# Two of four top-8 rounds on the larger halves of split rows, with fillers and order laid anew

## The chip, the cores and the metric

The kernel runs on the eight cores of one Trainium2 chip. Each core computes four of the 32 sequences and no core talks to another. The time is the device time of the slowest core, in microseconds. TensorE (PE), VectorE (DVE), ScalarE (ACT), GpSimd (POOL) and SyncE (SP) each run their own instruction list in order and meet at semaphores.

## The reference

The input x is 32 x 128 x 128, that is 32 sequences of 128 tokens with 128 channels. Three blocks follow one another, each with a residual and a layer norm over the channels behind it.

1. A mixer: RMS norm, a causal convolution over four tokens, SiLU, a projection to a step size, values and a gate, rotation of the values, a decaying sum over the tokens in chunks of 32, a mix of the heads, the gate, and a projection.
2. Cross attention to a context with 16 heads of 8 channels. Of the 128 scores of a query only the 32 largest are kept, the others are set to minus infinity ahead of the softmax:

```python
scores = jnp.einsum('bhqe,bhke->bhqk', Q, K) / jnp.sqrt(E)
top_k = max(16, L // 4)                     # L = 128: 32
top_vals, top_idx = jax.lax.top_k(scores, top_k)
sparse = jnp.full_like(scores, -jnp.inf)
scores = sparse.at[bi, hi, qi, top_idx].set(top_vals)
A = jax.nn.softmax(scores, axis=-1)
```

3. A feed-forward block of 512 hidden channels with activations, weights and biases rounded to fixed point.

## The kernel before

**Units.** The attention of a core is cut into 32 units. Unit u holds two heads of one sequence, so eight units make a sequence. Its scores are a tile of 128 queries x 2 heads x 128 keys. TensorE makes them (`scores`), ScalarE copies them to `sc_sb` (`scores_copy`, eight slots), and VectorE finds the 32 largest of each row in four rounds (`top_round`, L828 to L867; step `top.n` is round n % 4 of unit n // 4). A round is a MAX8 for each of the two heads (the eight largest of a row) and, in all rounds but the last, a MATCH_REPLACE8 for each that writes the row anew to `rest` with these eight overwritten. That one is recorded as a short MATCH_VALUE_LOAD and the MATCH_REPLACE8 itself.

**Behind the rounds.** POOL subtracts the 32nd largest from the scores (`gaps`, L768) and the largest from the scores (`falls`, L778), TensorE turns both (`turn_gaps`, `weigh`), ScalarE takes the sign of the gap and its square (`signs`), TensorE sums them to a rank (`rank`), ScalarE makes the bar from it (`barred`), TensorE adds the bar (`bar_rest`), ScalarE takes the exponential (`exps`), TensorE multiplies by the values (`times_v`). The last unit is finished otherwise: its `rest` marks the kept scores, and VectorE masks and scales (`probs_last`, L990).

**Mixer and feed-forward.** The mixer runs in three groups: sequence 0, sequence 1, sequences 2 and 3. Group 0 runs ahead of all rounds, mostly on VectorE. Groups 1 and 2 run beside the rounds on ACT, POOL and PE; VectorE gives them four scans each (`cum`, `chunk_cum`, `state`, `carry_cum`, L930). Unit 8 needs group 1, unit 16 needs group 2. The output part (attention projection, norm, feed-forward, norm, store) runs in the groups sequences 0 and 1, sequence 2, sequence 3.

**The order.** One list, `ORDER` (L110 to L186), names all steps of all engines. Each engine walks through it and issues the steps it has a part in, so the list sets the order within each engine and nothing else; the engines wait for each other at semaphores.

**Fillers.** TensorE also runs matmuls of which nothing is used. `warm.n` (L1466) and `idle.n` (L1476) multiply a tile of halves by itself into unused columns: `WARM` counts 72 of them, `IDLE` 56. `pad.n` (L1482) adds products of a zero tile to the open sum in `ps_probsT`, 25 in all, and each `weigh` (L1705) opens its sum with one more such product, 31 in all.

## Time and profile before

| | |
|---|---|
| Runs | 137.49, 137.38 and 136.01 us, median 137.38 |
| Span of the profiled execution, slowest core | 135.6 us (cores from 134.0 to 135.6) |
| Profiled execution's own time | not given apart; the two longer runs are 1.8 us above the span |
| PE busy | 119.6 us, 88% |
| VectorE busy | 117.2 us, 86% |
| ScalarE busy | 110.3 us, 81% |
| POOL busy | 87.9 us, 65% |
| DMA | 2.46 MB, nearly all in the first four of 40 slices |

The page also cuts the span into 40 slices of 3.4 us; a digit is the busy share in tenths, and PEclk is the granted TensorE clock in tenths of full speed.

```profile
PE   5799989989867999999689998899999888898990
DVE  5439498998999999999999999999999999993342
ACT  4268988998779689888998489979898999998651
POOL 7987357897799397997896348723848584450410
PEclk9999999999999999999998699999999999999998
```

A busy PE is not PE at its peak, since matmuls overlap and the fillers count as busy. Idle time of an engine matters only where another one waits for it. Two durations of one instruction have to be kept apart. The mean of a row runs from its start to its end; two instructions in a row overlap, so that one costs its engine less than its duration.

### The profile page before, as it was taken

What the parts mean: (1) busy time and instruction counts of PE and PEld (TensorE: products, weight loads), DVE (VectorE), ACT (ScalarE), POOL (GpSimd) and SP (SyncE); (2) the same over time, 40 slices, a digit from 0 to 9 for tenths busy, and PEclk for the clock granted to TensorE, in tenths of its full rate; (3) what the DMA queues carried; (4) which work ended last, traced back from release to release, by engine and by line L of the source; (5) the groups of instructions that cost most, each with busy time, mean ns of one, the idle gap of its engine ahead of it and who ended that gap; (6) DMA issues with size and microseconds to landing.
All of it is one profiled execution on the core that took longest, in us unless ns stands there. A gap on an engine that the chain in (4) does not pass through costs nothing.

```text
span 135.6 us, 3339 instructions; the slowest of 8 cores (134.0 to 135.6 us)
## 1 busy us (share of the span) xinstructions
PE 119.6 (88%) x847; PEld 93.2 (69%) x847; DVE 117.2 (86%) x696; ACT 110.3 (81%) x361; POOL 87.9 (65%) x180
## 2 busy tenths in 40 slices
PE   5799989989867999999689998899999888898990
PEld 3577667768654967887477876777768767767770
DVE  5439498998999999999999999999999999993342
ACT  4268988998779689888998489979898999998651
POOL 7987357897799397997896348723848584450410
PEclk9999999999999999999998699999999999999998
DMA  3892000000000000000000000000000000010001
GB/s 70 166 265 85 2 5 5 0 0 0 0 2 5 0 0 0 2 0 7 0 0 0 5 2 2 2 0 0 5 2 0 0 5 0 2 39 2 5 0 39
DMA packets 3069, 2.46 MB, mean 18 GB/s; under 512 B 229, under 2 KB 2794, under 8 KB 3050
## 3 DMA queue, kind: packets, MB, share of 16 engines
q1 hardware_dynamic: 2906, 2.18, 6.5%
q8 instruction: 7, 0.11, 0.3%
q14 instruction: 12, 0.10, 0.3%
q10 hardware_dynamic: 144, 0.07, 0.2%
HBM read 1.99 MB, written 0.26 MB: 17 GB/s over the span
## 4 chain that ended last, share of the span: by engine, by line
PE 40%; ACT 24%; POOL 15%; DVE 9%; issue 9%; ACTq 0%; POOLq 0%
PE ps_probsT L1464 12%; PE ps_rank L1464 6%; PE ps_scores L1464 6%; PE ps_ctx L1464 5%; DVE top L843 4%; DVE rest L863 3%; ACT qT L1047 3%; PE ps_rank L1702 3%; ACT barredT L1313 3%; PE ps_e L1464 3%; PE ps_d L1464 3%; ACT prT L1330 2%; POOL fall L784 2%; ACT signT L1304 2%; POOL convdiag L656 2%
## 5 line engine op out<-in xcount | busy, mean ns | idle before, releaser
L843 DVE MAX8 top<-rest 128x8 f32<-128x128 f32 x192 | 45.9, 282 | 0.0
L863 DVE MATCH_REPLACE8 rest<-top,rest 128x128 f32<-128x128 f32 x130 | 35.0, 278 | 0.0
L784 POOL TENSOR_TENSOR fall<-sc_sb,top 128x256 f32<-128x256 f32 x31 | 19.5, 631 | 8.6 <-PE ps_probsT L1464 7.2
L774 POOL TENSOR_TENSOR gap<-sc_sb,top 128x256 f32<-128x256 f32 x31 | 19.1, 616 | 5.2 <-DVE top L843 2.7
L1464 PE MATMUL ps_scores<-kmaskT,qT 128*128 128x256 f32 x62 | 20.1, 407 | 0.1
L1464 PE MATMUL ps_probsT<-ident_sb,fall 128*128 128x128 f32 x124 | 19.5, 281 | 0.0
L1313 ACT ACTIVATE barredT<-ps_rank,cst 128x256 bf16<-128x256 f32 x31 | 14.7, 474 | 3.9 <-PE ps_rank L1464 3.0
L1464 PEld LDWEIGHTS ps_probsT<-ident_sb,fall 128*128 128x128 f32 x124 | 16.9, 198 | 0.9 <-issue 0.5
L863 DVE MATCH_REPLACE8 rest<-top,sc_sb 128x128 f32<-128x128 f32 x64 | 17.2, 277 | 0.0
L1464 PEld LDWEIGHTS ps_ctx<-vaug,prT 128*128 128x128 f32 x120 | 15.4, 191 | 0.6 <-ACT prT L1330 0.2
L843 DVE MAX8 top<-sc_sb 128x8 f32<-128x128 f32 x64 | 15.1, 278 | 0.7 <-ACT sc_sb L1047 0.7
L1464 PE MATMUL ps_ctx<-vaug,prT 128*128 128x9 f32 x120 | 15.0, 244 | 0.0
L1464 PE MATMUL ps_probsT<-half,zeros 128*128 128x256 bf16 x56 | 12.4, 276 | 2.9 <-ACT prT L1330 2.1
L1330 ACT ACTIVATE prT<-ps_probsT 128x256 f32<-128x256 f32 x31 | 11.8, 380 | 3.7 <-PE ps_probsT L1464 3.5
L1306 ACT ACTIVATE nonzeroT<-signT 128x256 bf16<-128x256 bf16 x31 | 12.9, 417 | 1.0
L1702 PE MATMUL ps_rank<-ident_sb,gap 128*128 128x128 f32 x62 | 12.5, 284 | 1.3 <-ACT barredT L1313 1.2
L1047 ACT ACTIVATE sc_sb<-ps_scores 128x256 f32<-128x256 f32 x31 | 11.7, 377 | 1.6 <-PE ps_scores L1464 1.6
L1304 ACT ACTIVATE signT<-ps_rank 128x256 bf16<-128x256 f32 x31 | 11.9, 384 | 0.7 <-PE ps_rank L1702 0.7
L1464 PEld LDWEIGHTS ps_probsT<-half,zeros 128*128 128x128 bf16 x56 | 5.8, 105 | 7.4 <-issue 4.0
L1464 PEld LDWEIGHTS ps_scores<-kmaskT,qT 128*128 128x128 f32 x62 | 9.6, 195 | 1.4 <-issue 1.0
L863 DVE MATCH_VALUE_LOAD rest<-top,rest 128x8 f32 x130 | 10.3, 79 | 0.0
L1702 PEld LDWEIGHTS ps_rank<-ident_sb,gap 128*128 128x128 f32 x62 | 7.2, 145 | 3.8 <-issue 2.8
(334 smaller groups left out, 282.4 us busy)
## 6 DMA issues: line engine op xcount, KB each, us to landing
w_sb<-in_w SPq DMA_DIRECT2D x2, 256.0 KB
wts<-in_weights SPq DMA_DIRECT2D x2, 192.0 KB, 5.2
win_sb<-in_in_proj_w SPq DMA_DIRECT2D x1, 256.0 KB, 5.5
cst<-in_late SPq DMA_DIRECT2D x1, 204.5 KB, 5.5
x_sb<-in_x SPq DMA_DIRECT2D x1, 192.0 KB, 6.8
ctx_sb<-in_ctx SPq DMA_DIRECT2D x1, 192.0 KB, 7.1
out<-out_sb SPq DMA_DIRECT2D x1, 128.0 KB, 1.9
out<-out_sb SPq DMA_DIRECT2D x2, 64.0 KB, 1.6
```

Of the source, the lines that this page charges most:

```text
L656: st.done(g_.tensor_scalar(convdiag[:, j, :], ident, convw[:, j:j + 1], None, ALU.mult))
L774: g_.tensor_tensor(gap[:, u % MARKS, :, :], sc_sb[:, s, :, :], top[:, s, :, TOPK - 1:TOPK].broadcast_to([P, HG, S]), ALU.subtract)\
L784: g_.tensor_tensor(fall[:, u % MARKS, :, :], sc_sb[:, s, :, :], top[:, s, :, 0:1].broadcast_to([P, HG, S]), ALU.subtract)\
L843: ins = v.max(top[:, s, j, 8 * r:8 * r + 8], left(j))
L863: ins = v.match_replace(rest[:, u % RESTS, j, :], top[:, s, j, 8 * r:8 * r + 8], left(j), TAKEN)
L1047: return a.activation(out_, in_, ACT.Identity, bias=bias, scale=scale)
L1304: a.activation(signT[:, n, :], ps_rank[:, GAP_AT], ACT.Sign).then_inc(q["signs_made"], 1)
L1306: a.activation(nonzeroT[:, n, :], signT[:, n, :], ACT.Square).then_inc(q["nonzero_made"], 1)
L1313: a.activation(barredT[:, u % MARKS, :], ps_rank[:, RANK_AT], ACT.Relu, bias=rank_from)\
L1330: ins = a.activation(out_, in_, ACT.Exp, scale=SCALE)
L1464: return t.matmul(out_, lhsT, rhs, start=start, stop=stop)
L1702: ins = t.transpose(ps_rank[:, token(j)], gap[:, u % MARKS, j, :], ident)
```

## The change

1. For units 1 to 30 the 128 scores of a row are split in two halves of 64 and compared in pairs, key k with key k + 64. `highs` writes the larger of each pair to the first 64 columns of a new tile `split` (four slots), `lows` the smaller to the last 64. Both are tensor_tensor instructions of VectorE on two units at once (units 2 and 3, 4 and 5, and so on; 1 and 30 alone), so there are 14 wide pairs (128x256) and two narrow ones (128x128). Rounds 0 and 1 look only at the 64 larger ones, rounds 2 and 3 at all 128 columns. Rounds overwrite `split` in place. Units 0 and 31 stay as they were. (The 16 largest of the larger halves lie within the 32 largest of the row: above any of them are at most 15 larger ones and their 15 partners.)
2. The zero products are gone: `pad`, the opening product of `weigh`, and the tile `zeros`. `IDLE` is now 28 places with two matmuls each, 56 as before. `WARM` has the same counts; `warm.12` and `warm.13` now stand at the end of the list.
3. Single-operation tensor_scalars, on POOL and in steps that both POOL and VectorE may run, get a second operation that changes nothing, and `quantise` rounds first and limits then.
4. `lnv`, a small work tile, is taken per group. `weigh.0` loses its wait for the zeros.
5. `ORDER` is new throughout. Rounds of several units now interleave (`top.9 top.12 top.10`). Around unit 16 and at the end it reads as below. The feed-forward of sequence 2 (`x2.1` and on) used to start ahead of the last rounds and now starts behind them.

```diff
-IDLE = (9, 12, 5, 2, 6, 1, 3, 4, 1, 3, 3, 2, 5,)
-PAD = (9, 4, 2, 2, 2, 6,)
+HALF, BATCH = S // 2, 2
+IDLE = (2,) * 28
...
+    weigh.10 top.51 rank.11 x1.2 top.60 times_v.7 gaps.12 barred.11 top.61 residual.1 x1_turn.2 bar_rest.10
+    ctx_copy.0 turn_gaps.12 x1T_copy.2 top.57 falls.12 exps.10 project_q.2 signs.12 lows.14 times_v.8 top.54
+    weigh.11 q_copy.2 scores.16 top.58 bar_rest.11 rank.12 times_v.9 times_v.10 top.55 top.59 scores_copy.16 gaps.13
+    barred.12 top.62 scores.17 exps.11 gaps.14 turn_gaps.13 weigh.12 scores_copy.17 top.63 inverse.0 highs.16
+    scores.18 gaps.15 signs.13 lows.16 bar_rest.12 idle.14 top.64 rank.13 falls.13 scores_copy.18 exps.12 top.68
...
+    ctx_copy.3 last_exps.31 weigh.30 top.127 bar_rest.30 inverse.3 barred.30 normalise.3 sum_of_top.31 probs.31
+    on_turn.2 attn_residual.2 oT_copy.2 exps.30 attn_out.2 x2.1 probs_turn.31 probs_turn.32 times_v.30 clip_x2.1
+    exps.31 exps.32 times_v.31 x2_round.1 times_v.32 hidden_bias.1 xq_turn.1 attn_sum.2 xqT_copy.1 attn_rstd.2
+    hidden.1 idle.26 idle.27 h_round.1 x2.2 clip_x2.2 clip_hidden.1 xq_turn.2 warm.10 ffn_residual.1 xqT_copy.2
+    relu.1 hidden_bias.2 hidden.2 ffn_residual.2 clip_hidden.2 ffn_out.1 out_sum.1 out_mean.1 ffn_out.2 out_spread.1
+    warm.11 out_sum.2 out_rstd.1 out_rstd.2 out_offset.1 out.1 out.2 warm.12 warm.13
...
+        def split_in_two(u):
+            return 0 < u < UNITS - 1
+        def batch(u):
+            return range(u, min(BATCH * (u // BATCH + 1), UNITS - 1))
...
-                self.e.tensor_scalar(out_[:, c], in_[:, c], EXP_CEIL, None, ALU.min).then_inc(m[g].sem(ready), 1)
+                self.e.tensor_scalar(out_[:, c], in_[:, c], EXP_CEIL, 0.0, ALU.min, ALU.max).then_inc(m[g].sem(ready), 1)
...
-                st.done(g_.tensor_scalar(ident2[:, :], ident, 2.0, None, ALU.mult))
+                st.done(g_.tensor_scalar(ident2[:, :], ident, 2.0, 0.0, ALU.mult, ALU.add))
...
-                st.done(g_.tensor_scalar(t, src, 64.0, 127.0, ALU.mult, ALU.min))
+                st.done(g_.tensor_scalar(t, src, 64.0, MAGIC, ALU.mult, ALU.add))
                 st.wait()
-                st.done(g_.tensor_scalar(u, t, -128.0, MAGIC, ALU.max, ALU.add))
+                st.done(g_.tensor_scalar(u, t, MAGIC + 127.0, MAGIC - 128.0, ALU.min, ALU.max))
...
-                    g_.tensor_scalar(hu[part_], hr[part_], MAGIC + 127.0, None, ALU.min)\
+                    g_.tensor_scalar(hu[part_], hr[part_], MAGIC + 127.0, MAGIC - 128.0, ALU.min, ALU.max)\
...
                 if r == 0 and u > 0:
-                    v.wait_ge(q["scores_copied"], u)
+                    if split_in_two(u):
+                        v.wait_ge(q["highs_made"], u // BATCH + 1)
+                    else:
+                        v.wait_ge(q["scores_copied"], u)
+                if r == ROUNDS // 2 and split_in_two(u):
+                    v.wait_ge(q["lows_made"], u // BATCH + 1)
 
                 def left(j):
-                    return rest[:, u % RESTS, j, :] if r > 0 else sc_sb[:, s, j, :]
+                    if split_in_two(u):
+                        return split[:, u % PAIRED, j, 0:HALF if r < ROUNDS // 2 else S]
+                    return rest[:, j, :] if r > 0 else sc_sb[:, s, j, :]
...
+            def halves(u, op, at, made):
+                which = batch(u)
+                v.wait_ge(q["scores_copied"], which[-1])
+                wait(v, q["topk_done"], which[-1] - PAIRED + 1)
+                s, p, n = u % SLOTS, u % PAIRED, len(which)
+                v.tensor_tensor(split[:, p:p + n, :, at], sc_sb[:, s:s + n, :, 0:HALF], sc_sb[:, s:s + n, :, HALF:S],
+                                op).then_inc(q[made], 1)
+            def highs(u):
+                halves(u, ALU.max, slice(0, HALF), "highs_made")
+            def lows(u):
+                halves(u, ALU.min, slice(HALF, S), "lows_made")
...
                 wait(t, q["probsT_copied"], u)
-                mm(ps_probsT[:, 0:HG * S].rearrange("p (j s) -> p j s", j=HG), zeros[:, :],
-                   half[:, :].unsqueeze(1).broadcast_to([P, HG, S]), stop=False)
                 for j in range(HG):
-                    mm(ps_probsT[:, token(j)], fall[:, u % MARKS, j, :], ident, start=False, stop=False)
+                    mm(ps_probsT[:, token(j)], fall[:, u % MARKS, j, :], ident, start=(j == 0), stop=False)
```

## Rows read from the trace of the kernel before

**Rows 1.** Spans and mean granted clock of the cores; two of eight.

```profile
core 5: 135.6 us, clock 0.985
...
core 6: 134.0 us, clock 0.999
```

**Rows 2.** Groups by shape, VectorE, whole span: busy us, mean ns.

```profile
L843 DVE MAX8 top<-rest 128x8 f32<-128x128 f32 x192 | 45.9, 282 | 0.0
...
L863 DVE MATCH_REPLACE8 rest<-top,rest 128x128 f32<-128x128 f32 x130 | 35.0, 278 | 0.0
```

**Rows 3.** VectorE in order of time (start us, length us), unit 17.

```profile
74.71 0.47 DVE L843 MAX8 top<-sc_sb 128x8 f32<-128x128 f32 x2
...
75.09 0.07 DVE L863 MATCH_VALUE_LOAD rest<-top,sc_sb 128x8 f32 x1
...
77.81 0.47 DVE L843 MAX8 top<-sc_sb 128x8 f32<-128x128 f32 x2
```

**Rows 4.** VectorE in order of time: its waits among the rounds.

```profile
21.10 0.49 DVE L843 MAX8 top<-sc_sb 128x8 f32<-128x128 f32 x2 [0.46 <-ACT sc_sb L1047]
...
31.51 0.17 DVE L930 TENSOR_TENSOR_SCAN carr<-fade,seeds 128x4 f32<-128x4 f32 x1 [0.68 <-POOL seeds L566]
...
71.58 0.49 DVE L843 MAX8 top<-sc_sb 128x8 f32<-128x128 f32 x2 [0.21 <-ACT sc_sb L1047]
```

**Rows 5.** Busy time by stretch, core 5: PE, PEld, DVE, ACT, POOL, clock.

```profile
70.00:80.00 10.00, 9.36 (x62) 7.84 (x60) 9.79 (x63) 7.17 (x22) 6.08 (x12) 0.83 0.01 2
...
110.00:120.00 10.00, 9.13 (x76) 7.41 (x75) 10.00 (x66) 9.70 (x35) 5.21 (x15) 1.00 0.05 16
```

**Rows 6.** VectorE behind the last round: core 5, then core 0.

```profile
123.35 0.49 DVE L998 SCALAR_TENSOR_TENSOR masked<-rest,ex 128x128 f32<-128x128 f32 x2 [1.43 <-ACT ex L1319]
...
122.03 0.48 DVE L998 SCALAR_TENSOR_TENSOR masked<-rest,ex 128x128 f32<-128x128 f32 x2
```

**Rows 7.** VectorE by shape: what elements cost.

```profile
L882 DVE TENSOR_SCALAR xnp<-ps_rank 128x128 f32<-128x128 f32 x1 | 0.3, 292 | 1.0 <-PE ps_rank L1498 1.0
...
L984 DVE TENSOR_SCALAR hu<-ps_scores 128x512 f32<-128x512 f32 x1 | 0.7, 691 | 1.3 <-PE ps_scores L1464 1.3
...
L903 DVE TENSOR_TENSOR ra<-ps_b,cst 128x128 f32<-128x128 f32 x1 | 0.3, 284 | 0.0
```

**Rows 8.** VectorE and POOL in order of time, 51 to 56 us.

```profile
51.29 0.61 POOL L774 TENSOR_TENSOR gap<-sc_sb,top 128x256 f32<-128x256 f32 x1
...
51.53 0.92 DVE L930 TENSOR_TENSOR_SCAN cum<-keep,dt_ 128x256 f32<-128x256 f32 x1
...
54.04 0.60 POOL L546 TENSOR_TENSOR step_sum<-cc 128x248 f32<-128x248 f32 x1
...
54.17 0.50 DVE L930 TENSOR_TENSOR_SCAN cdr<-keepc,cc 128x7 f32<-128x7 f32 x1
```

**Rows 9.** VectorE by shape: the same kinds of scan elsewhere.

```profile
L930 DVE TENSOR_TENSOR_SCAN fin<-shrink,vin 128x256 f32<-128x256 f32 x1 | 0.7, 675 | 0.0
...
L930 DVE TENSOR_TENSOR_SCAN cdr<-keepc,cc 128x3 f32<-128x3 f32 x2 | 0.3, 153 | 0.0
```

**Rows 10.** POOL by shape: tensor_scalar with different pairs of operations.

```profile
L697 POOL TENSOR_SCALAR w_t<-w_sb 128x512 f32<-128x512 f32 x2 | 3.9, 1946 | 0.2
...
L701 POOL TENSOR_SCALAR w1q<-w_u 128x512 bf16<-128x512 f32 x1 | 0.6, 617 | 0.1
...
L489 POOL TENSOR_SCALAR zm<-ze 128x256 f32<-128x256 f32 x1 | 0.8, 843 | 0.1
...
L482 POOL TENSOR_SCALAR xnp<-xnr 128x256 f32<-128x256 f32 x1 | 0.4, 400 | 0.6 <-ACT xnr L1047 0.6
```

**Rows 11.** In order of time, the head.

```profile
4.34 0.50 PEld L1464 LDWEIGHTS ps_c<-ident,x_sb 128*128 128x128 f32 x2 [1.88 <-issue]
...
9.15 0.81 ACT L1047 ACTIVATE kmaskT<-ps_ctx,bkmask,vec 128x128 f32<-128x128 f32 x2 [0.35 <-POOL bkmask L641]
```

**Rows 12.** TensorE by shape: the zero products.

```profile
L1464 PE MATMUL ps_probsT<-half,zeros 128*128 128x256 bf16 x56 | 12.4, 276 | 2.9 <-ACT prT L1330 2.1
```

More of the change, by code:

```diff
@@ new lines @@
+    carry.2 weigh.7 signs.8 top.39 bar_rest.7 top.42 scores_copy.14 gaps.9 mix.2 exps.7 rank.8 times_v.4 top.46
+    mx_copy.2 weigh.8 barred.8 gated.2 top.43 turn_gaps.9 bar_rest.8 scores.15 highs.12 gaps.10 signs.9 times_v.5
+    top.47 project_out.2 top.48 gaps.11 exps.8 rank.9 scores_copy.15 fold.0 top.52 falls.9 barred.9 mixer_sum.2
+    top.53 falls.10 turn_gaps.10 signs.10 mixer_mean.2 lows.12 highs.14 rank.10 top.49 mixer_spread.2 weigh.9 top.56
+    bar_rest.9 barred.10 idle.13 mixer_rstd.2 falls.11 turn_gaps.11 top.50 times_v.6 exps.9 mixer_offset.2 signs.11
@@ new lines @@
+    times_v.15 barred.16 lows.18 top.80 ctx_copy.1 turn_gaps.17 scores.23 inverse.1 weigh.16 top.74 signs.17
+    normalise.1 bar_rest.16 rank.17 falls.17 scores_copy.23 top.78 attn_residual.0 copy_weights.0 falls.18 idle.15
+    top.75 barred.17 top.84 on_turn.0 hidden_bias.0 gaps.18 exps.16 scores.24 oT_copy.0 top.79 turn_gaps.18
+    scores_copy.24 attn_out.0 top.85 gaps.19 signs.18 weigh.17 top.81 bar_rest.17 scores.25 attn_sum.0 rank.18
+    lows.20 idle.16 exps.17 idle.17 highs.22 attn_mean.0 scores_copy.25 falls.19 top.82 weigh.18 barred.18
@@ new lines @@
+    attn_spread.0 turn_gaps.19 times_v.16 top.88 signs.19 bar_rest.18 idle.18 scores.26 top.83 falls.20 rank.19
+    attn_rstd.0 top.92 scores_copy.26 attn_offset.0 top.93 barred.19 gaps.20 scores.27 x2.0 idle.19 top.86
+    residual.2 idle.20 idle.21 scores_copy.27 turn_gaps.20 exps.18 clip_x2.0 top.89 signs.20 weigh.19 top.87
+    bar_rest.19 rank.20 lows.22 exps.19 gaps.21 lows.24 barred.20 top.90 x2_round.0 turn_gaps.21 weigh.20 signs.21
+    bar_rest.20 xq_turn.0 top.91 rank.21 highs.24 gaps.22 exps.20 top.94 scores.28 times_v.17 falls.21 barred.21
@@ new lines @@
+    xqT_copy.0 top.96 turn_gaps.22 weigh.21 scores_copy.28 signs.22 hidden.0 top.95 bar_rest.21 rank.22 top.100
+    gaps.23 exps.21 times_v.18 top.101 falls.22 barred.22 scores.29 h_round.0 ffn_residual.0 top.97 falls.23
+    turn_gaps.23 clip_hidden.0 top.98 idle.22 weigh.22 signs.23 bar_rest.22 rank.23 highs.26 scores_copy.29 top.99
+    times_v.19 exps.22 top.104 barred.23 gaps.24 times_v.20 relu.0 times_v.21 top.108 turn_gaps.24 weigh.23 top.102
+    scores.30 signs.24 bar_rest.23 times_v.22 top.103 scores_copy.30 rank.24 top.109 ffn_out.0 exps.23 gaps.25
@@ new lines @@
+    gaps.28 idle.24 attn_spread.1 scores.31 barred.27 top.117 falls.28 attn_rstd.1 turn_gaps.28 times_v.25 top.118
+    out_offset.0 signs.28 weigh.27 bar_rest.27 top.119 rank.28 scores_copy.31 highs.30 times_v.26 exps.27 gaps.29
+    lows.30 barred.28 top.120 out.0 neg_max.30 turn_gaps.29 falls.29 times_v.27 top.121 signs.29 weigh.28 top.122
+    bar_rest.28 rank.29 exps.28 idle.25 top.123 barred.29 weigh.29 top.124 sum_of_top.30 gaps.30 bar_rest.29
+    times_v.28 neg_max.31 turn_gaps.30 top.125 attn_offset.1 exps.29 falls.30 signs.30 times_v.29 top.126 rank.30
@@ L639, in setup_keys @@
                 g_.wait_ge(q["early_loaded"], 16)
[L640 to L641 removed]
+                st.done(g_.tensor_scalar(bvmask[:, :], keymask, bv_sb, 0.0, ALU.mult, ALU.add))
+                g_.tensor_scalar(bkmask[:, :], keymask, bk_sb, 0.0, ALU.mult, ALU.add).then_inc(q["heads_made"], 1)
             def setup_mix(_):
```

167 lines of the change are left out of this document (65 added, 102 removed).

## The prediction

> **What bounds the kernel now.** I read the spans of the cores first. Core 5, the slowest, takes 135.6 us, core 6 takes 134.0 us at a granted clock of 0.999 [rows 1]. The three runs are 137.49, 137.38 and 136.01 us. The profiled execution has no time of its own on record; I take it to stand 1.8 us above its span, at the 137.4 us of the two longer runs, which is also the median. A change within 1% of this (136.0 to 138.8) can't be told from none.
>
> Then the groups by shape. A MAX8 lasts 282 ns and a MATCH_REPLACE8 278 ns [rows 2]. In order of time one unit is 3.10 us from its first MAX8 to that of the next unit, with no idle time between them [rows 3]; 32 units are 99 us of the span. VectorE waits only three times among the rounds: 0.46 us for unit 1, 0.68 us for the mixer, and 0.21 us for the scores of unit 16 [rows 4]. So VectorE sets the pace from unit 0 on.
>
> It isn't alone, though. The wait at unit 16 is the mixer's group 2, which comes just in time through ACT, POOL and PE. And core 5 had its clock at 0.83 between 70 and 80 us, which is a mix of its two levels, 1.2 and 2.4 GHz [rows 5]. VectorE did not lose by it then: its rounds ended when those of core 0 did. But behind them it waited 1.43 us for ACT on core 5 and not at all on core 0 [rows 6]. A lag of ACT and PE that arose at 75 us was still there at 122 us. With ACT busy 9.70 of 10 us ahead of the end [rows 5], that path runs at VectorE's pace with little to spare.
>
> **The change part by part.** *Narrow rounds.* The two halved rounds of a unit have four MAX8 and four MATCH_REPLACE8, so 30 x 8 = 240 instructions read 64 elements less. Between 128 and 512 elements an instruction of VectorE grows from 292 to 691 ns, 1.04 ns an element [rows 7]. 240 x 64 x 1.04 ns = 16.0 us less. No MAX8 of 64 is in the trace; the far end is that it saves half of this, 8 us. I take 16.0, since a MATCH_VALUE_LOAD of 8 elements in the same queue takes only 0.07 us [rows 3], so short instructions are cheap here.
>
> *Highs and lows.* A tensor_tensor of 128 elements lasts 284 ns [rows 7]; 128 more at 1.04 ns make 417 ns. Of that the next instruction hides some: two MAX8 of 282 ns take 0.47 us together [rows 3], so 0.09 us. 28 wide ones at 0.33 and 4 narrow ones at 0.19 are 10.0 us more. The bounds are the elements alone, 8.1 us, and nothing hidden, 12.9 us.
>
> *Waiting for POOL.* These two steps read two tensors in SBUF, as the mixer's scans do, and the rounds don't. A scan of 128x256 lasts 675 ns [rows 9], but the one that began 0.24 us into a gap on POOL lasted 0.92 us, and one of seven elements beside POOL's `step_sum` 0.50 us, where three elements take 153 ns [rows 8, 9]. That is 0.24 and 0.34 us too long, and both ended just as if they had begun when POOL was done. Groups 1 and 2 have eight such scans, and I read all eight: the other six show nothing of the kind, or hardly. So 0.58/8 = 0.073 us for one, and 32 x 0.073 = 2.3 us. The bounds are zero and a wait of 0.29 us each time, 9.3 us. I take the mean of the eight, since highs and lows meet the same POOL queue.
>
> The Trainium skill, SBUF — State Buffer, section "SBUF: two separate sides", says that VectorE and GpSimd share a pair of ports under an exclusive lock, that an instruction of VectorE with two SBUF inputs needs it, and that whoever comes second is blocked until the other's instruction is over. By this rule any POOL instruction that reads SBUF would do, and the change would be worth almost nothing; it is the third rival below.
>
> *New waits on VectorE.* Round 0 waits for highs, round 2 for lows, and highs for the copied scores of both units. In the new order no highs or lows stands directly ahead of the round that needs it, and batches wait for scores copied long before, so nothing. If that cover is gone, each costs the 0.09 us of overlap, 32 x 0.09 = 2.9 us at most. What would queue behind such a wait is the next round, and POOL's gaps behind that.
>
> VectorE in all: -16.0 + 10.0 + 2.3 = **-3.7 us**.
>
> *The head.* PE stood 1.88 us ahead of the first transposes, until POOL had made two scaled identities, and ACT waited 0.35 us for `bkmask` [rows 11]. A tensor_scalar with min alone takes 843 ns for 256 elements and one with min and max 400 ns; max and add, or mult and min, 1946 ns for 512, add and mult 617 ns [rows 10]. So the second operation makes POOL faster. The 0.35 us of ACT goes, and about as much at PE, where the next transposes wait for `xs` anyway. Bounded by what is late next, **-0.6 us** (0 to -0.9).
>
> *The other tensor_scalars.* Four quantise steps of 512 save 1.33 us each [rows 10], and the three `hu` steps, min alone before, gain too: over 5 us of POOL. They are off the path, which they cover: POOL takes the blocking by highs and lows out of this. I count 0.
>
> *Zero products and fillers.* 56 matmuls with 12.4 us of busy time go [rows 12], and the 56 of idle stay. PE is not what VectorE waits for, so 0. The cover is the clock; without it see the fourth rival.
>
> *The end.* `last_exps` and `sum_of_top.31` stand earlier in ACT's queue, the feed-forward of sequence 2 later. The first takes up to 0.7 us out, the copies it passes; the second moves x2.1, two roundings, a 512-wide copy and its relu between those of sequence 3, on ACT and PE, and one of the three faster `hu` helps it. I count 0, with -0.7 to +1.2 as bounds.
>
> Sum: -3.7 - 0.6 = -4.3 us, so 137.4 - 4.3 = **133.1 us**. The dip of the clock is left in, as in the profiled execution. Its own range, with the bounds taken half way, is 131 to 135.6 us.
>
> **Rivals.** *The rest holds it (18%).* Unit 16 waits for the mixer, and ACT and PE keep their pace. For: the 0.21 us and the lag that lasted [rows 4, 6]. Against: the new order calls for the scores of unit 16 five rounds ahead instead of two, POOL is faster, PE has less to do. If units 1 to 15 give nothing, half of 3.7 us is lost: 135.0 us. If the second half gives nothing either, only the head is left: 136.8 us.
>
> *Better than forecast (14%).* The order keeps highs and lows clear of POOL, and the clock never falls. 2.3 us and the 1.6 us between cores 5 and 6 [rows 1] go as well: 129.2 us. Against it is that the order list sets no time between engines.
>
> *Every split meets POOL (7%).* Each of the 32 waits. POOL is busy 65% of the span with instructions of about 0.6 us; at a mean remainder of 0.3 us that is 32 x 0.65 x 0.3 = 6.2 us instead of 2.3, so 137.0 us. Where gaps begin at the end of the same round that highs follows, each wait is the 0.29 us seen: 9.3 us, VectorE +3.3, with the head 140.1 us, slower than before. It decides from 0.2 us of wait per split. For it: both waits in rows 8. Against: six of eight scans had none. By the page named above the first of these is the ordinary case.
>
> *The clock (6%).* With 56 products fewer PE falls to 1.2 GHz more often. One dip cost core 5 some 1.6 us; four more than now give 133.1 + 6.4 = 139.5 us. Against: all cores ran at 1.00 but for one dip, with PE busy 9 of 10 us.
>
> *It does not do what it says (3%).* MAX8 saves only half: 141.1 us.
>
> **Chances.** The forecast keeps 52%. Faster by over 1% (below 136.0 us): 51 of these, 9 of the first rival and 14 of the second, 74%. Within 1%: 9 of the first rival, 2 of the third, 2 others, 13%. Slower: 5 + 5 + 3 = 13%. The range from 130.0 to 137.4 us leaves about a tenth out on either side.
>
> **What will show it.** MAX8 and MATCH_REPLACE8 in two forms, the narrow ones near 215 ns; tensor_tensor of 256 elements near 0.42 us, and how many stand at 0.6 or more; POOL's one-line tensor_scalars near 400 ns; VectorE's idle time ahead of unit 16 and behind the last round; the granted clock by stretch. I am wrong if the narrow forms are not 60 to 70 ns shorter, if the mean split lasts over 0.6 us, or if VectorE idles over 2 us among the rounds.

## The result and the profile after

The changed kernel takes 134.93 us (134.65 to 135.05 in four runs) against 136.9 us (136.01 to 137.49) of the kernel before: a ratio of 0.985, with a 95% interval of 0.981 to 0.989. That is 2.0 us less, where 4.3 us were forecast; direction and range held, but less than half of the forecast gain came. Executions that took over 1.5% more than the fastest of the same kernel, or in which one die was over 1% slower at a lower clock, are left out of the ratios below and of the times beside them, unless the text says so.

The page of the changed kernel, its slowest core: span, busy time by engine, VectorE and ScalarE in 40 slices, and the shares of the chain that ended last.

```profile
span 133.2 us, 3317 instructions; the slowest of 8 cores (131.3 to 133.2 us)
...
PE 116.0 (87%) x791; PEld 89.4 (67%) x791; DVE 114.2 (86%) x728; ACT 109.9 (83%) x361; POOL 78.3 (59%) x179
...
DVE  5436678999999899999999999999999999983441
ACT  3266989998899989878999879799989989999552
...
PE 50%; ACT 20%; DVE 10%; issue 9%; POOL 8%; DMA 2%; ACTq 0%; POOLq 0%
```

VectorE is at nine tenths or more, but for one slice, from a fifth of the span to nine tenths of it. The row below it matters as much: ScalarE is at seven to nine all that time, with a run of nines ahead of the last rounds' end.

The fastest core of the same execution, core 3, takes 131.3 us, the slowest, core 5, 133.2. Both have the full clock, 1.000: the dip of [rows 5] is gone in this execution, and the 1.9 us between the cores are something else (1.6 us of them are there by the first scores, below).

VectorE and then POOL by shape (busy us, mean ns, idle time before), core 5:

```profile
L866 DVE MAX8 top<-split 128x8 f32<-128x64 f32 x120 | 20.6, 214 | 0.0
...
L886 DVE MATCH_REPLACE8 split<-top,split 128x64 f32<-128x64 f32 x120 | 24.2, 209 | 0.0
...
L899 DVE TENSOR_TENSOR split<-sc_sb 128x256 f32<-128x256 f32 x28 | 13.1, 494 | 0.5 <-ACT sc_sb L1085 0.5
```

```profile
L761 POOL TENSOR_SCALAR hu<-hr 128x512 f32<-128x512 f32 x3 | 1.9, 631 | 3.8 <-ACT hr L1085 3.7
...
L710 POOL TENSOR_SCALAR w_t<-w_sb 128x512 f32<-128x512 f32 x2 | 1.7, 842 | 0.0
```

Against [rows 2] the narrow forms are 68 and 69 ns shorter. The split of 256 elements takes 494 ns on this core, and 473 to 495 as the mean over a core's 28, where I had written 420. The weight rounding `w_t` fell from 1946 ns [rows 10] to 842 by a different pair of operations, and the clip `hu` to 631; with one operation it takes 1488 (e2 below).

I cut each trace in three: start to the first scores on VectorE, the rounds from there to the end of the last MATCH_REPLACE8, and the stretch behind it to the end of the span. A core with the full clock stands for each kernel where there was one. e7 computes wrong values: POOL's gaps and falls leave out all but the first column.

| kernel | core, clock | first scores at | rounds | behind | ratio to before (95%) |
|---|---|---|---|---|---|
| before | 0, 1.000 | 17.15 | 104.97 | 12.1 | 1 |
| changed | 3, 1.000 | 16.12 | 101.55 | 13.7 | 0.985 (0.981 to 0.989) |
| before, slowest core | 5, 0.985 | 16.91 | 105.01 | 13.7 | |
| changed, slowest core | 5, 1.000 | 17.70 | 101.76 | 13.7 | |
| e4, POOL's forms alone | 4, 1.000 | 16.33 | 104.64 | 12.1 | 0.992 (0.989 to 0.996) |
| e5, no split | 1, 1.000 | 16.10 | 104.01 | 12.3 | 0.997 (0.994 to 1.000) |
| e1, old end | 4, 0.995 | 16.25 | 101.77 | 14.5 | 1.004 (1.000 to 1.008) |
| e2, old POOL forms | 5, 0.930 | 16.80 | 113.43 | 15.4 | 1.093 (1.089 to 1.096) |
| e9, old rounding | 6, 0.963 | 16.20 | 108.47 | 15.1 | 1.051 (1.043 to 1.058) |
| e7, narrow gaps | 0, 1.000 | 16.66 | 100.17 | 13.6 | 0.977 (0.971 to 0.983) |
| e3, splits twice | 6, 0.964 | 16.58 | 114.35 | 13.1 | 1.089 (1.083 to 1.094) |
| e6, no idle fillers | 1, 1.000 | 16.11 | 101.50 | 13.7 | 0.995 (0.990 to 0.999) |
| e8, end moved | 0, 1.000 | 16.11 | 101.73 | 13.4 | 0.982 (0.977 to 0.986) |
| e10, and the clip waits | 1, 1.000 | 16.16 | 101.76 | 13.0 | 0.979 (0.975 to 0.983) |
| e11, and ScalarE moved | 7, 1.000 | 16.10 | 101.77 | 14.0 | 0.988 (0.984 to 0.992) |
| e12, split in old order | 2, 0.965 | 16.17 | 114.80 | 16.5 | 150.3 us against 137.3, one run; five others 153.5 to 154.4 |

So on cores with the full clock the rounds gave 3.4 us (3.7 forecast), and the end took 1.6 us back (0 forecast). On the two slowest cores the end is equally long: that of before had lost 1.6 us there to the dip of [rows 5], and that of the changed kernel, without a dip, loses as much to something else. The stretch ahead of the first scores got 0.8 us shorter on the fastest cores (16.91 to 16.12) and not at all on the slowest (17.56 to 17.70), and the slowest core of before had been one with early scores.

The end of the changed kernel on core 5, in order of time:

```profile
119.34 0.68 ACT L1357 ACTIVATE ex<-sc_sb,negmax 128x128 f32<-128x128 f32 x2
...
120.13 0.49 DVE L1036 SCALAR_TENSOR_TENSOR masked<-rest,ex 128x128 f32<-128x128 f32 x2 [0.67 <-ACT ex L1357]
...
123.44 0.30 DVE L992 BATCH_NORM_STATS2 bst<-ps_e 128x6 f32<-128x128 f32 x1 [1.37 <-PE ps_e L1502]
...
126.19 0.37 ACT L1085 ACTIVATE xqT<-ps_d,minus_magic 128x128 bf16<-128x128 f32 x1 [0.63 <-PE ps_d L1852]
...
127.01 0.40 PE L1502 MATMUL ps_scores<-xqT,w1T 128*128 128x128 bf16 x4
...
127.44 0.69 DVE L1022 TENSOR_SCALAR hu<-ps_scores 128x512 f32<-128x512 f32 x1 [1.68 <-PE ps_scores L1502]
...
130.26 0.44 ACT L1085 ACTIVATE out_sb<-ps_c,nb,rs 128x128 f32<-128x128 f32 x1
...
130.39 0.41 DVE L1004 TENSOR_SCALAR out_sb<-ps_d,mv,rs 128x128 f32<-128x128 f32 x1 [0.78 <-ACT rs L1118]
...
130.72 0.83 SPq L476 DMA_DIRECT2D out<-out_sb  x2
```

Four things are longer or shorter than before. `masked` waits 0.66 to 0.69 us for ScalarE on every core, where the cores of before without a dip waited for nothing [rows 6]. From there to `bst` it is 3.31 us instead of 3.6. From `bst` to `hu` it is 4.0 us instead of 3.36: the input of the hidden product is copied by 126.6 and the product starts at 127.01, since the residual of sequence 2 and a bias are queued in between. And both outputs are ready within 0.1 us of each other, so the two stores are issued in one 0.83 us row, and it is 2.37 us to the end instead of 1.95.

### The profile page after: what moved, and what is told of

It reads as the page before. It is cut to its first block, busy times and chain, and to the rows that moved or that the text cites. A ratio compares the mean times of both kernels' runs of the same rounds, so it can differ in the third digit from the quotient of the medians.

```text
span 133.2 us, 3317 instructions; the slowest of 8 cores (131.3 to 133.2 us)
## 1 busy us (share of the span) xinstructions
PE 116.0 (87%) x791; PEld 89.4 (67%) x791; DVE 114.2 (86%) x728; ACT 109.9 (83%) x361; POOL 78.3 (59%) x179
## 4 chain that ended last, share of the span: by engine, by line
PE 50%; ACT 20%; DVE 10%; issue 9%; POOL 8%; DMA 2%; ACTq 0%; POOLq 0%
PE ps_probsT L1502 9%; PE ps_ctx L1502 9%; PE ps_scores L1502 8%; PE ps_rank L1502 7%; PE ps_rank L1734 5%; PE ps_d L1502 4%; PE ps_b L1502 3%; ACT barredT L1351 3%; PE ps_e L1502 2%; DVE split L886 2%; DVE top L866 2%; DMA x_sb<-in_x 2%; ACT signT L1342 2%; DVE split L899 2%; POOL gap L787 1%
## 5 line engine op out<-in xcount | busy, mean ns | idle before, releaser
L866 DVE MAX8 top<-split 128x8 f32<-128x64 f32 (+1 forms) x240 | 47.7, 248 | 0.0
L886 DVE MATCH_REPLACE8 split<-top,split 128x64 f32<-128x64 f32 (+1 forms) x180 | 40.3, 232 | 0.0
L787 POOL TENSOR_TENSOR gap<-sc_sb,top 128x256 f32<-128x256 f32 x31 | 20.5, 665 | 13.7 <-DVE top L866 13.3
L1502 PE MATMUL ps_probsT<-ident_sb,fall 128*128 128x128 f32 x124 | 20.0, 284 | 0.3
L1502 PEld LDWEIGHTS ps_probsT<-ident_sb,fall 128*128 128x128 f32 x124 | 16.5, 191 | 1.6 <-issue 1.0
L1502 PE MATMUL ps_ctx<-vaug,prT 128*128 128x9 f32 x120 | 15.1, 242 | 0.0
L899 DVE TENSOR_TENSOR split<-sc_sb 128x256 f32<-128x256 f32 (+1 forms) x32 | 14.1, 470 | 0.9 <-ACT sc_sb L1085 0.9
L886 DVE MATCH_VALUE_LOAD split<-top,split 128x8 f32 x180 | 14.6, 81 | 0.0
L1342 ACT ACTIVATE signT<-ps_rank 128x256 bf16<-128x256 f32 x31 | 11.9, 383 | 2.6 <-PE ps_rank L1734 2.3
L1344 ACT ACTIVATE nonzeroT<-signT 128x256 bf16<-128x256 bf16 x31 | 12.9, 417 | 1.0
L1502 PE MATMUL ps_rank<-nonzeroT,by_nonzero 128*128 128x256 bf16 x31 | 8.6, 277 | 1.4 <-ACT nonzeroT L1344 1.2
L1502 PE MATMUL ps_ctx<-half 128*128 128x256 bf16 x56 | 9.5, 273 | 0.0
L1502 PE MATMUL ps_d<-half 128*128 128x256 bf16 x39 | 8.4, 356 | 1.0 <-POOL half L619 1.0
```

The lines of the kernel that those rows point to most:

```text
L787: g_.tensor_tensor(gap[:, u % MARKS, :, :], sc_sb[:, s, :, :], top[:, s, :, TOPK - 1:TOPK].broadcast_to([P, HG, S]), ALU.subtract)\
L866: ins = v.max(top[:, s, j, 8 * r:8 * r + 8], left(j))
L886: ins = v.match_replace(after(j), top[:, s, j, 8 * r:8 * r + 8], left(j), TAKEN)
L899: v.tensor_tensor(split[:, p:p + n, :, at], sc_sb[:, s:s + n, :, 0:HALF], sc_sb[:, s:s + n, :, HALF:S], op).then_inc(q[made], 1)
L1342: a.activation(signT[:, n, :], ps_rank[:, GAP_AT], ACT.Sign).then_inc(q["signs_made"], 1)
L1344: a.activation(nonzeroT[:, n, :], signT[:, n, :], ACT.Square).then_inc(q["nonzero_made"], 1)
```

## Experiments

### The old end in the new kernel

My first theory for the longer end was its order alone. The edit, with the other steps behind round 120 in their old places too:

```
- ... top.122 ... last_exps.31 ... exps.30 attn_out.2 x2.1 probs_turn.31 ... xq_turn.1 ... hidden.1 ... warm.11 ... out.1 out.2
+ top.122 ... x2.1 ... x2_round.1 ... xq_turn.1 ... last_exps.31 ... hidden.1 ... probs_turn.31 ... out.1 out_sum.2 ... out.2
```

> The changed kernel with the steps behind round 120 in the order of the kernel before: the feed-forward of sequence 2 (x2.1 to hidden.1) goes ahead of the last rounds' work again, the last exponents of unit 31 stand where they stood, and the two last stores are issued apart. Theory: the stretch from the last round to the end, 13.6 us in the changed kernel against 12.1 before, is longer because of this order alone; expected: that stretch near 12.1 us, the time 133.4 us, 0.974 of the kernel before. Rival: the end is longer because ScalarE comes out of the denser rounds with a backlog, whatever stands behind; then the stretch stays at 13.3 us or more and the time at 134.6 us or more (0.983).

It became slower, and the stretch 14.5 us. ScalarE ahead of the end and what VectorE waited for, core 4:

```profile
116.48 0.40 ACT L1085 ACTIVATE q<-q,magic 128x128 f32<-128x128 f32 x1
...
119.45 0.68 ACT L1357 ACTIVATE ex<-sc_sb,negmax 128x128 f32<-128x128 f32 x2
...
120.24 0.49 DVE L1036 SCALAR_TENSOR_TENSOR masked<-rest,ex 128x128 f32<-128x128 f32 x2 [2.22 <-ACT ex L1357]
```

With x2.1 and its rounding back ahead of the last exponents, `ex` comes at 119.45 and `masked` waits 2.22 us instead of 0.67. The back half did what I said: from `bst` to `hu` 3.36 us again, and 1.9 us from the last output to the end. In time it cost 2.2 us, more than the 0.8 us of this stretch. In the profiled execution two cores also came late to the first scores (18.3 and 20.1 us) and three had a mean clock of 0.98 and an end of 15.2 to 15.7 us. So the theory fell for the larger share. The old order suits an end that ScalarE enters ahead of VectorE; in the changed kernel ScalarE enters it late (next section), and its order had already moved the exponents up.

### No split

```
-            return 0 < u < UNITS - 1        # split_in_two
+            return False
```

with `rest` four units deep and highs and lows out of the order.

> The changed kernel with its new order, fillers and POOL forms, but without the split: no highs and lows, all four rounds of every unit over 128 wide rows. Theory: the split takes 240 x 68 ns = 16.3 us from VectorE and gives it 15.0 us of splitting, so without it the rounds are 1.3 us longer: 136.2 us, 0.995 of the kernel before, and the stretch from the first scores to the last round 102.9 us against 101.6. Rival 1: the new order and the fillers made the whole gain and the split is worth nothing; then 134.9 us (0.985). Rival 2: the splits cost the other queues something that the VectorE sum does not show (gaps on POOL went from 616 to 665 ns); then this kernel is the faster one, 134.5 us or less.

The theory held, with a larger size: the rounds are 2.5 us longer than in the changed kernel (1.3 expected, with each split counted at its whole 494 ns). The same order now has an end of 12.3 us, and on the cores with the full clock `masked` waits for nothing. Core 1:

```profile
118.61 0.68 ACT L1355 ACTIVATE ex<-sc_sb,negmax 128x128 f32<-128x128 f32 x2
...
120.04 0.48 DVE L1034 SCALAR_TENSOR_TENSOR masked<-rest,ex 128x128 f32<-128x128 f32 x2
...
122.72 0.30 DVE L990 BATCH_NORM_STATS2 bst<-ps_e 128x6 f32<-128x128 f32 x1 [1.38 <-PE ps_e L1500]
```

Here `ex` starts 1.5 us ahead of the end of the rounds (120.12), in the changed kernel 0.1 us ahead of it (119.34 and 119.46 on core 5). With the split VectorE ran 2.5 us faster than this, ScalarE's work stayed the same, and 1.4 us of the gain came back behind the last round: 0.7 in front of `masked` and 0.6 between `masked` and `bst` (3.31 against 2.68 us). That the lateness comes with the faster rounds is shown. That ScalarE alone makes it isn't: over 98 to 118 us it is busy 18.5 of 20 us on core 3 of the changed kernel, and it waits there for products of TensorE.

From `bst` on the two kernels are alike (4.00 us to `hu`, 2.37 from the last output to the end). So against the kernel before, the new order by itself makes the end 0.2 us longer: 0.9 less up to `bst`, 0.6 more to `hu`, 0.1 more to the output and 0.4 more at the stores.

The second thing it shows: new order, fillers and POOL forms without the split bring 0.3% (0.0 to 0.6), no more than the POOL forms alone (next).

### POOL's forms, alone and taken back

```
-    g_.tensor_scalar(..., MAGIC + 127.0, None, ALU.min)
+    g_.tensor_scalar(..., MAGIC + 127.0, MAGIC - 128.0, ALU.min, ALU.max)   # and its like
```

e4 puts these lines into the kernel before; e2 takes them out of the changed kernel; e9 takes only the three rounding lines out.

> The kernel before with one part of the change alone: POOL's tensor_scalars in their new, two-operation form (with the new rounding of weights); order, wide rounds and fillers as before. In the new order the old forms cost 14 us, since POOL's weight rounding (4.2 us in two instructions) held up gaps, and VectorE then waited up to 4.8 us for scores. Theory: the old order leaves these instructions room, so here the quick forms bring next to nothing: the head at most 0.6 us, the rounds none; 136.4 to 137.4 us, 0.995 to 1.001 of the kernel before. Rival: the slow forms also held the old order back; then the stretch of the rounds gets shorter by over 1 us and the time is 135.8 us or less (0.99).

Between the two: 1.05 us, nearly all in the head (16.2 to 17.2 us to the first scores over the cores, against 16.9 to 17.6), 0.33 us in the rounds. The old order had room for slow POOL instructions, as the prediction said.

> The changed kernel with every POOL tensor_scalar of the change back in its form of before (one operation where it had one, the rounding of weights as it was); order, split rounds and fillers stay. Theory: the second operation makes these instructions faster (the row of the 128x512 clip goes back from 631 to about 1490 ns, w_t from 842 to about 1950 ns), but POOL has room in the rounds, so the rounds stay at 101.6 us from the first scores to the last round, within 0.3; what can show is the end, where the clip of the hidden values of sequence 2 lies ahead of the last stores (up to +0.9 us), and the head (up to +0.3): 134.9 to 136.0 us, 0.985 to 0.993 of the kernel before. Rival: the quick POOL work is what made room for the gaps in the rounds; then the rounds grow by 1 us or more and the time is 136.5 us or more.

Far outside both: 149.1 us, 14 us above the changed kernel. POOL, VectorE and TensorE in order of time, core 7, and two stretches (PE, PEld, DVE, ACT, POOL busy; clock):

```profile
39.52 2.28 POOL L710 TENSOR_SCALAR w_t<-w_sb 128x512 f32<-128x512 f32 x1
...
41.88 1.94 POOL L712 TENSOR_SCALAR w_u<-w_t 128x512 f32<-128x512 f32 x1
...
47.51 0.61 POOL L787 TENSOR_TENSOR gap<-sc_sb,top 128x256 f32<-128x256 f32 x1 [0.24 <-POOL biasq L714]
...
50.17 0.51 DVE L899 TENSOR_TENSOR split<-sc_sb 128x256 f32<-128x256 f32 x1 [4.33 <-ACT sc_sb L1085]
```

```profile
82.21 1.22 PE L1502 MATMUL ps_probsT<-ident_sb,fall 128*128 128x128 f32 x4 [2.10 <-POOL fall L797]
...
93.34 0.43 DVE L899 TENSOR_TENSOR split<-sc_sb 128x256 f32<-128x256 f32 x1 [3.01 <-ACT sc_sb L1085]
```

```profile
80.00:82.00 2.00, 0.11 (x2) 0.00 (x0) 2.00 (x16) 0.95 (x3) 1.92 (x3) 0.95 0.00 0
...
82.00:84.00 2.00, 1.79 (x9) 1.73 (x10) 2.00 (x19) 0.32 (x1) 2.00 (x5) 0.50 0.01 4
```

The two halves of the weights' rounding take 4.2 us where they took 1.5 (842 + 612 ns); the gap queued behind them starts at 47.51; TensorE waits for that gap with its scores queued behind, ScalarE has nothing to copy, and the split at 50.17 has waited 4.33 us. Two more waits, of 3.0 and 4.8 us, follow at 93 and in front of unit 31. The one at 93 comes by way of the clock. The second weight rounding (76.93 to 80.88) holds up a fall, TensorE does next to nothing from 80 to 82 us, and behind that its clock is at 0.50 until 94 us; VectorE goes on at full pace until 90 and then waits 3.0 us for scores.

> The changed kernel with only the rounding of the feed-forward weights and biases (quantise_w1, quantise_w2, quantise_bias) in its old form; every other POOL instruction in the quick form. Theory: of the three stalls of VectorE seen with all old forms (4.3 us at 50, 3.0 us at 93, 4.8 us at 122) the first two follow from the weights' rounding, 2.3 + 1.9 us in a row with gaps queued behind, and the third from the two clips of the hidden values (2.94 us); so here two stalls of 3 to 4.5 us stay and the third goes: + 7 to + 11 us with what the granted clock gives back after a stall, 142 to 146 us (1.035 to 1.065). Rival: the stalls come from the many small instructions and the clip; then the time is 138 us or less.

143.5 and 144.7 us in two executions and 145.9 and 146.1 in the other two, inside the theory's range: by the first two the rounding alone costs 9 of the 14.2 us. The third stall, in front of unit 31, is gone, as said; of the two that stay the first is 4.0 us, the second only 1.8 on most cores. The remaining forms, the clips of 2.9 us among them, make the rest. My count of 0 for these instructions was right for the old order and wrong for the new one, where they are worth more than the whole change brings.

### What a split costs, and what POOL does to it

```
+                v.tensor_tensor(again[...], sc_sb[..., 0:HALF], sc_sb[..., HALF:S], op)   # ahead of each split
```

> The changed kernel with each of the 32 splitting instructions (28 of 128x256, 4 of 128x128) issued twice; the first of each pair writes to a tile of its own that nobody reads. Theory: VectorE sets the pace of the rounds throughout and a split costs its whole 494 ns there, so the time grows by 28 x 0.494 + 4 x 0.304 = 15.0 us, to 149.9 us (1.094 of the kernel before). Rival 1: VectorE has slack behind the splits; then it grows by less than 13 us. Rival 2: the two of a pair do not both meet POOL, and the second runs at its undisturbed length of 417 ns: + 12.9 us, 147.8 us, with the mean of the row near 455 ns.

Core 5:

```profile
L900 DVE TENSOR_TENSOR again<-sc_sb 128x256 f32<-128x256 f32 x28 | 14.1, 505 | 1.4 <-ACT sc_sb L1087 1.2
...
L901 DVE TENSOR_TENSOR split<-sc_sb 128x256 f32<-128x256 f32 x28 | 15.2, 543 | 0.0
```

The 32 added instructions cost 148.6 - 134.9 = 13.7 us, 0.43 each, between the expectations of 15.0 and 12.9. The clock fell to 0.94 to 0.98, so part of it can be waiting. The second of a pair does meet POOL: its mean of 543 ns is above the 494 of the changed kernel. It does settle that VectorE has no slack in the rounds. That a split's whole length counts it doesn't show: 0.43 us is 0.1 less than the 505 and 543 ns that these rows last.

```
-  g_.tensor_tensor(gap[:, u % MARKS, :, :], sc_sb[:, s, :, :], top[...].broadcast_to([P, HG, S]), ALU.subtract)
+  g_.tensor_tensor(gap[:, u % MARKS, :, 0:1], sc_sb[:, s, :, 0:1], top[...], ALU.subtract)     # falls alike
```

> The changed kernel with POOL's gaps and falls cut to the first column of each row (the other columns keep a constant, so the selection is computed from wrong values; every wait, every turn and every other instruction stays). It takes about 36 us of POOL work out of the rounds. Theory: the splits are long where they run beside POOL's tensor_tensor; without those the mean of the 128x256 split goes from 494 to about 420 ns, the rounds get 28 x 0.075 = 2.1 us shorter, and earlier gaps bring no more since VectorE hardly waits; 132.9 us, 0.970. Rival 1: the split's length has nothing to do with POOL (mean stays over 470 ns), and the time at 134.6 us or more. Rival 2: the gaps are on the way of the scores through TensorE and ScalarE; then ScalarE's chain gets shorter too and the time falls below 132 us.

The rounds are 1.4 us shorter on core 0 and 0.9 us on most others, not 2.1: VectorE's busy time in them falls by 1.04 us (100.38 on core 3 of the changed kernel, 99.34 on core 0 here) and its waits by 0.3 us. The splits' mean by core falls from 473 to 495 down to 451 to 468 ns, not to 417. On core 0 four of the 28 are still long, 0.51 to 0.90 us, and each began while POOL ran mixer work. So the theory was too simple, and neither rival fits. In the changed kernel itself the meeting is plain, VectorE and POOL in order of time:

```profile
66.48 0.61 POOL L797 TENSOR_TENSOR fall<-sc_sb,top 128x256 f32<-128x256 f32 x1 [0.63 <-PE ps_probsT L1502]
...
66.60 0.77 DVE L899 TENSOR_TENSOR split<-sc_sb 128x256 f32<-128x256 f32 x1
...
71.18 0.75 DVE L899 TENSOR_TENSOR split<-sc_sb 128x256 f32<-128x256 f32 x2
...
71.34 1.05 POOL L787 TENSOR_TENSOR gap<-sc_sb,top 128x256 f32<-128x256 f32 x1 [0.49 <-DVE top L866]
```

A fall that began 0.12 us ahead of the split runs until 67.09, and the split lasts 0.77 instead of 0.42 us, to 67.37. The other way round the gap that starts beside a running pair of splits lasts 1.05 us instead of 0.61, to 72.39, 0.46 us behind the pair's end. Whoever is second is held until the first ends, and then needs about 0.15 us less than its whole length. The Trainium skill, SBUF — State Buffer, section "SBUF: two separate sides", calls this an exclusive lock on a shared pair of ports; the trace agrees. Of its price only a part comes due here: on core 5, 20 of the 28 wide splits last 0.40 to 0.43 us, as they run first, beside nothing, or beside a POOL instruction about to end. The eight others make the price, 28 x 0.056 to 0.078 = 1.6 to 2.2 us over all 28, by core.

### Fillers

```
-IDLE = (2,) * 28
+IDLE = (0,) * 28
```

> The changed kernel without the 56 filling products of its idle steps (9.5 us of TensorE in the changed kernel's profile, two at each of 28 places in the rounds and behind them); the fillers at the start and at the very end stay. Theory: they take no time from anybody, and what they buy is the granted clock, which stood at 1.0 on all cores of the changed kernel's profile; without them stretches of the rounds fall to the lower level on most cores (a mean of 0.96 to 0.99 over the span), each such stretch costs 1 to 2 us of waiting for scores or at the end, and the time is 136 to 138 us, 0.992 to 1.005 of the kernel before. Rival: TensorE's own work in the rounds is even enough; then the clock stays at 1.0 and the time at 134.3 to 135.0 us (0.979 to 0.985).

It came as the theory has it: 136.1 us, clocks of 0.962 to 1.000, and the two cores that kept 1.0 had the changed kernel's span. Core 6, where the dip is in the rounds:

```profile
40.00:60.00 20.00, 17.28 (x91) 12.70 (x90) 19.66 (x123) 17.43 (x50) 15.93 (x29) 0.83 0.01 2
...
60.00:80.00 20.00, 18.57 (x129) 14.66 (x127) 18.52 (x122) 17.42 (x56) 11.48 (x20) 1.00 0.01 1
```

The clock is at 0.83 between 40 and 60 us, and VectorE then idles 1.48 of the next 20 us. So the 9.5 us of fillers keep the clock up. They are worth 1.3 us by the two ratios; part of what separates these cores is again the time of the first scores (18.0 us on core 6). Whether the zero products that the change took away did the same in the kernel before wasn't tried.

### A better end

e8 moves four steps behind the last round:

```
- times_v.32 hidden_bias.1 xq_turn.1 ... hidden.1 idle.26 idle.27 ... xq_turn.2 warm.10 ffn_residual.1 ... hidden_bias.2 hidden.2
+ times_v.32 xq_turn.1 hidden_bias.1 ... hidden.1 ffn_residual.1 hidden_bias.2 idle.26 idle.27 ... xq_turn.2 warm.10 ... hidden.2
```

> The changed kernel with some steps of the end moved: the turn of sequence 2's rounded values ahead of its hidden bias, the residual of sequence 2 and the hidden bias of sequence 3 ahead of the turn of sequence 3's values, and the last reciprocal root of sequence 2 earlier; all before them stays. Theory: TensorE's three short steps between the turn and the hidden product of sequence 3 keep that product from starting when its input is copied (126.5 us on core 5, it started at 127.0), and ScalarE's copy of sequence 2 keeps the root of sequence 3 waiting 0.25 us; both go, so the stretch from the last round to the end is 12.9 us instead of 13.6: 134.2 us, 0.980 of the kernel before. Rival: the feed-forward of sequence 2 ends last as well, since its output was ready only 0.13 us ahead; then nothing or up to 0.3 us comes of it (0.983 to 0.985).

Half of it came, 13.4 us. VectorE's second rounding of sequence 3 now fell beside POOL's clip (core 0):

```profile
123.56 0.61 POOL L761 TENSOR_SCALAR hu<-hr 128x512 f32<-128x512 f32 x1 [2.58 <-ACT hr L1085]
...
123.65 0.61 DVE L1014 TENSOR_SCALAR q<-q 128x128 f32<-128x128 f32 x1
```

0.61 us for 0.23. So e10 makes the clip wait:

```
+                    if f == LAST - 1:
+                        g_.wait_ge(*o[LAST].at("q2_ready"))
```

> The kernel with the moved end steps and one more wait: POOL's clip of sequence 2's hidden values (128x512, 0.61 us) starts only when VectorE has rounded sequence 3's values. In the run with the moved steps alone VectorE's 128x128 rounding took 0.61 us beside that clip, against 0.23 us in the changed kernel, and ate the gain. Theory: the two engines take turns at something they share, so with the wait the rounding is back at 0.23 us and the stretch from the last round to the end 0.35 us shorter, 13.0 us: 134.0 us, 0.978 of the kernel before. Rival: the length of that rounding comes from elsewhere (its operand's arrival) and stays at 0.6; then nothing changes (0.981).

```profile
123.72 0.23 DVE L1016 TENSOR_SCALAR q<-q 128x128 f32<-128x128 f32 x1
...
124.10 0.61 POOL L763 TENSOR_SCALAR hu<-hr 128x512 f32<-128x512 f32 x1 [3.04 <-DVE q L1016]
```

The rounding is back at 0.23 us and the end at 13.0 us, as expected; 134.2 us and a ratio of 0.979. This is the fastest kernel here that computes the right result. Its interval (0.975 to 0.983) still overlaps that of the changed kernel, so that it beats it rests on the stretch: 13.0 against 13.7 us on every core with the full clock. The rule of the Trainium skill, same page, section "Who interferes with whom", that VectorE's `tensor_scalar` can take the shared pair too, agrees with these two rows.

> The same and, on ScalarE behind the last round, the last unit's exponents and its sums ahead of the copies of sequence 3's context and its logarithms, with the output copy of the heads behind x2 of sequence 2. Theory: ScalarE is busy without a break from 117 us to the copy of the last turned weights, so its order is what the end waits for; the reciprocal starts 0.5 us earlier, the copy of the heads 0.6 us later, and the sum into ps_e ends 0.2 to 0.4 us earlier: 133.7 us, 0.976 of the kernel before. Rival: the heads' copy becomes the last to arrive; then it is equal or up to 0.3 us slower than without this (0.978 to 0.980).

```
- ... ctx_copy.3 last_exps.31 ... inverse.3 barred.30 ... sum_of_top.31 ... oT_copy.2 exps.30 attn_out.2 x2.1 probs_turn.31
+ ... last_exps.31 barred.30 ... sum_of_top.31 ctx_copy.3 inverse.3 ... exps.30 x2.1 oT_copy.2 attn_out.2 probs_turn.31
```

Core 7:

```profile
121.48 0.27 PE L1778 MATMUL ps_probsT<-ident_sb,pr 128*128 128x128 f32 x1
...
122.87 0.30 DVE L994 BATCH_NORM_STATS2 bst<-ps_e 128x6 f32<-128x128 f32 x1 [2.89 <-PE ps_e L1504]
```

A miss, 1.0 us longer than e10: ready values stood since 119.98, but their turn was queued on TensorE behind attn_out.2, which waited for the later copy of the heads, and so started at 121.48. I had moved ScalarE's order and not looked at what was behind the waiting product.

### The split in the old order

> The split rounds and POOL's quick forms in the order of the kernel before (rounds one unit after the other, its filler counts, none of its zero products); the only steps moved are the scores of each odd unit, which follow those of the even unit at once, and the 32 splits, each just ahead of the rounds that need it. Theory: the new order serves to bring the scores two units ahead, and here they come late at some pairs, with VectorE waiting; narrow rounds and splits take 1.4 us from VectorE, waits give more than that back: 136.5 to 139 us, 0.994 to 1.01. Rival: the order does not matter once POOL's forms are quick (0.992 alone); the split then brings its 1.4 to 2.4 us here too: 134 to 135 us, 0.975 to 0.983.

```
+    ... scores.2 scores_copy.2 scores.3 scores_copy.3 highs.2 top.8 top.9 lows.2 top.10 ...   # the old list otherwise
```

VectorE's waits, core 4:

```profile
DVE split L898 <- ACT sc_sb L1084: 7.5, 4, 4.0
...
DVE masked L1035 <- ACT ex L1356: 4.3, 1, 4.3
```

Far worse than the theory: 150.3 us in the quickest execution, 153.5 to 154.4 in the other five, the profiled one among them. The scores of a pair come late four times, up to 4.0 us, `masked` waits 4.3 us, and here too the clock fell to 0.92 to 0.98, so that not all of it is waiting for scores. The theory's direction stands: in this placing the old order loses far more than the split gains. Other placings of the splits in it weren't tried, so that only a wholly new order will do isn't shown.

## Why the prediction was right, and where it missed

*VectorE sets the pace.* Right for the rounds, and shown by e3 and e5. It doesn't set the pace behind them, nor ahead of them.

*Narrow rounds, -16.0 us.* 240 x 68 ns = 16.3 us by the rows' lengths. Right to 0.3 us; the element price of [rows 7] holds below 128 elements.

*Highs and lows, +10.0, and waiting for POOL, +2.3.* Right, the overlap of 0.09 us included. The row `71.18 0.75 ... x2` above shows it: two splits of 0.41 and 0.42 us take 0.75 together. Counted from the start of one instruction to that of the next (core 3), a wide split takes 0.393 us of its 0.473, and all 32 take 11.9 us where 12.3 were forecast; of this the meetings with POOL are 1.6, on core 5 2.2. The narrow rounds counted in this way save 15.7 us, and the MATCH_VALUE_LOADs take 0.5 us more, a term that the prediction hadn't. Scans and waits are 0.1 us less. Together that is -3.4 us on VectorE for a forecast of -3.7.

*New waits, 0.* 0.5 + 0.5 us ahead of the first splits, where the first scores of unit 1 had been waited for before [rows 4]; over the rounds VectorE idles 1.1 us in its longer waits, before 1.3. Right against the kernel before. Against e5 (0.6 us) the splits add 0.5 us.

*The other tensor_scalars, 0, cover of 5 us of POOL.* As a difference to the kernel before it was right to 0.3 us (e4). As a judgement of cover it was wrong: the new order has used that cover up, and without the quick forms the change would cost 14 us (e2).

*Zero products and fillers, 0, cover the clock.* The cover named is the right one (e6, +1.3 us without it). Without the fillers the clock falls; that zero products cost nothing was not tried by itself. The order with wide rounds shortened the rounds by a further 0.6 us against e4, which I had at 0; which of its moves did it wasn't tried.

*The head, -0.6.* This is one of the two steps that failed. POOL's two identities were the last to arrive in the kernel before: on all its cores ScalarE's first exponential (`ze`) starts at 7.55 to 7.59 us. Now it starts at 6.84 to 7.57, as the first load of x lands. "Bounded by what is late next" was right, but what is late next differs from core to core, and the slowest core decides. Core 3 and then core 5 of the changed kernel:

```profile
2.93 0.31 ACT L1130 ACTIVATE junk<-x_sb 128x128 f32<-128x128 f32 x1 [0.43 <-DMA x_sb<-in_x]
...
7.73 0.82 PE L1502 MATMUL ps_d<-half 128*128 128x256 bf16 x6
```

```profile
3.56 0.31 ACT L1130 ACTIVATE junk<-x_sb 128x128 f32<-128x128 f32 x1 [1.05 <-DMA x_sb<-in_x]
...
8.68 1.49 PE L1502 MATMUL ps_d<-half 128*128 128x256 bf16 x6
```

The load is 0.6 us later, and the same six fillers take 1.49 us instead of 0.82: one starts every 0.21 us instead of every 0.11. The mixer's projection is queued behind them, and ScalarE waits 0.90 us for it instead of 0.21. TensorE begins each execution at this slower rate, though the PEclk column reads 1.00 there, and what differs is when it leaves it. On the three cores with scores at 16.1 us the last slow filler is at 6.6 to 6.9 us, on the others (17.0 to 17.7) at 9.0 to 9.7. On core 2 of e1 it is at 15.2 and the scores at 20.1, on core 4 of e12 at 18.0 and 21.7. So the spread of the head is the load of x and this rate; why TensorE leaves the rate late on one core and early on another stays open.

*The end, 0, with -0.7 to +1.2.* This is the other step that failed: +1.6 us on every core with the full clock. I weighed the order of the steps against each other and left out that ScalarE arrives late when VectorE is faster. The row for it stood in the prediction: ScalarE had 9.70 of 10 us of work ahead of the end [rows 5], a path "with little to spare". I drew from it a rival in which the mixer holds unit 16, and not that the gain of the rounds can't all reach the end. e5 shows this part, 1.4 us; the order's own part is 0.2 us.

*The sum.* The prediction started from core 5 of before, with its dip left in. On the slowest core of each kernel the terms are: head +0.8 (forecast -0.6), rounds -3.3 (-3.7), end 0 (0), so -2.5 for -4.3, which is 137.4 to 134.9 us. That the end comes out at 0 there is luck: the dip's 1.6 us went, which the forecast had left in, and the 1.6 us of the late ScalarE came. On cores with the full clock (0 before, 3 changed) the terms are -1.0, -3.4 and +1.6, so about -2.9. The remaining half microsecond to the measured 2.0 is the start: the fourth run of the kernel before moved its median from 137.4 to 136.9. The first rival's time was the nearest (135.0 us), by chance: it held the rounds at unit 16, and the rounds gave nearly all that was forecast.

## What to carry to other kernels

When the engine that sets the pace is made quicker, look at the second busiest one in the last stretch before the end: how far it is ahead there is what part of the gain is paid back from (1.4 of 2.5 us here). Whether an instruction off the path is cheap is a property of the order and not of the instruction: cost it again at the place where the new order puts it, with what is queued behind. Filling products are part of the cover of a wait, since here the clock fell behind an idle TensorE. And compare like cores as well as the slowest ones: here the slowest core of before was slow at its end and that of the changed kernel at its start, and either comparison alone hides a term.
